# The input x loaded in two transfers, one for each sequence, with the first fillers and statistics tied to the first

## The chip, the cores and the metric

The kernel runs on all 8 NeuronCores of one Trainium2 chip. Each core computes its own 2 of the 16 sequences and holds all the weights, and the cores exchange nothing. The metric is the device time of the slowest core in microseconds (us); smaller is better. A profile shows one execution; its span runs from a core's first instruction to its last.

## The reference, cut to what matters

One decoder layer in float32 with three pre-norm residual branches, on x of shape (16, 256, 128) and a context of shape (16, 64, 128):

```
x = x + self_attention(layernorm(x))          # 16 heads of 8, causal softmax, a layernorm inside, Wo
x = x + cross_attention(context, layernorm(x))# one head of 128 over 64 context rows
x = x + mixture(layernorm(x))                 # 8 experts, 128 -> 512 -> 128, relu; gates by 1.5-entmax
```

What stands at the start of it, and so around the change, is the first layernorm: for each of the 256 tokens of a sequence the mean and variance over 128 features, then (x - mean) / sqrt(var + 1e-5), then the queries and keys of 16 heads.

## The kernel before, in words

A core has 512 tokens, in four tiles of 128 tokens: tiles 0 and 1 are its first sequence (b = 0), tiles 2 and 3 its second (b = 1). `x_t` holds them with the tokens of a tile on the partitions, [128, 4, 128] in float32, 256 KB. Most matrix products are made of two halves: a weight or an activation is split into a high part, made by ScalarE (ACT), and the rest, made by VectorE (DVE) or GpSimd (POOL), and three products are summed in PSUM.

The work of each engine is a list written out by hand (PE_ORDER, ACT_ORDER, DVE_ORDER, POOL_ORDER, SP_ORDER), a step being a name and a number such as `T.0`. An engine goes through its list in order, and each step waits on semaphores for what it reads. A step that waits holds back everything behind it on its engine.

The start of the lists, which the change touches:

- SP issues loads in this order: x (line 339), the parameters from W_V on (`par`, 411 KB, line 340), the context (line 341), then the expert weights w1 and w2 in four pieces each of 512 KB (lines 343 and 345). ACT issues the query and key weights (the first 128 KB of the parameters, line 816) and two small rows.
- DVE: `S.0 S.1 N.0 wqk.0 T.0 lok.0 N.1 QK.0 ...`. S.b is the statistics of sequence b (lines 986 to 992), N.b the normalised rows (line 998), wqk.0 the rest of the query and key weights (line 1005), T.0 the rest of the transposed rows `z` (line 1049). S.0 and S.1 wait for x.
- POOL: `R.0 R.1 lift.0 ...`; R.b raises var + eps to the power -1/2 (line 439).
- ACT: `wqk.0 tilt.0 w4.0 T.0 ...`. wqk.0 waits for the query and key weights, tilt.0 (line 839) and w4.0 (line 828) for `par`; T.0 (line 861) is the high half of `z`. Behind them come parts of queries and keys (QK), and among these w1.2 and w2.1 (lines 917 and 922), the high halves of expert weights; w1.2 waits for the second piece of w1, w2.1 for the first piece of w2. Behind w2.1 stand w1.0, T.1, V.0, w1.1, w1.3, w1.7 and more weights.
- POOL makes rests of expert weights too (lines 444 and 450), each after ACT's high half.
- PE starts with fillers, products of zeros with 512 columns (line 794) that no one reads: 10 before x, 1 after x, 2 after the first variance, 2 after the first inverse deviation, and as many more as a step's `+n` says. Then it transposes the normalised rows (T.0, line 533) and makes the queries and keys (lines 509, 510 and 513).

In PE's list a filler count is set so that PE has something to do while it would wait; the fillers of T.0 are `T.0@w+1`, those of QK.0 `QK.0@y+4`.

Of the kernel before, what the change touches and what calls it, by code (L numbers as in the profile page):

```python
# [32 lines left out]
B, S, E = 16 // CORES, 256, 128  # L33
# [117 lines left out]
def bass_decoder_layer(nc, x, ctx_t, params, rows, w1, w2, out):  # L151
    ctx = ExitStack()
    with ctx:
        def sb(name, shape, dt=F32):
            return ctx.enter_context(nc.sbuf_tensor(name, shape, dt))

        def sem(name):
            return ctx.enter_context(nc.semaphore(name))


        par = sb("par", [P, N_PARAMS])
        row = sb("row", [1, N_ROWS])
# [40 lines left out]
        x_t, ln, x1, x2 = (sb(n, [P, NT, E]) for n in ("x_t", "ln", "x1", "x2"))  # L203
# [7 lines left out]
        with nc.sbuf_tensor("stacks", [P, 2, NG, TOK], F32R) as stacks:  # L211
# [29 lines left out]
            | {"m": psum[:, 6, :], "y": psum[:, 7, :]}  # L241


        x_loaded, wqk_loaded, par_loaded, row_loaded, c_loaded = (
            sem(f"{n}_loaded") for n in ("x", "wqk", "par", "row", "c"))
        w1_loaded, w2_loaded = ([sem(f"{n}_loaded_{k}") for k in range(4)] for n in ("w1", "w2"))

        ident_made, mask_base, causal_made = sem("ident_made"), sem("mask_base"), sem("causal_made")
# [34 lines left out]
        def words(ap):  # L283
            return ap.bitcast(F32)
# [5 lines left out]
        def drained(eng, name, n):  # L290

            eng.wait_ge(free[BANK[name, n]], fill(name, n) + 1)
# [18 lines left out]
        def tokens(b):  # L311
            return slice(b * S, (b + 1) * S)

        def tiles(b):
            return range(2 * b, 2 * b + 2)
# [10 lines left out]
        def norm_input(which):  # L326
            return (x_t, att, x1, x2)[which]
# [8 lines left out]

        @block.sync
        def _(sp):
            sp.dma_start(x_t[:, :, :], x).then_inc(x_loaded, 16)
            sp.dma_start(par[:, W_V:N_PARAMS], params[:, W_V:N_PARAMS]).then_inc(par_loaded, 16)  # L340
            sp.dma_start(c_t[:, :], ctx_t).then_inc(c_loaded, 16)
            for k in range(4):
                sp.dma_start(w1_in[:, 2 * k:2 * k + 2, :], w1[:, 2 * k:2 * k + 2, :]).then_inc(w1_loaded[k], 16)
            for k in range(4):
                sp.dma_start(w2_in[:, 8 * k:8 * k + 8, :], w2[:, 8 * k:8 * k + 8, :]).then_inc(w2_loaded[k], 16)

            def maxima(n):

                b, pair = divmod(n, 2)
                drained(sp, "MT", n)  # L350
                at = 2 * ROWS * pair + 3
                sp.dma_start(words(stacks[at:at + ROWS + 1:ROWS, 0, :, tokens(b)]), words(nm[:, pair, tokens(b)]))\
                  .then_inc(nm_stacked[n], 16)

            def spread_gates(b):
                drained(sp, "GT", b)
                t = tokens(b)
                for e in range(NE):
                    sp.dma_start(gate_b[:, e, t], gT[e:P:NE, t].unsqueeze(1).to_broadcast([P // NE, NE, S]))\
                      .then_inc(g_spread[b][e], 16)  # L360

            for name, n, _, _ in SP_STEPS:
                {"MT": maxima, "GT": spread_gates}[name](n)


            for b in range(B):
                if b < B - 1:
                    sp.wait_ge(summed, len(UNITS) - B + b + 1)
                else:
                    sp.wait_ge(last_summed, 1)  # L370
                sp.dma_start(out[:, tokens(b)], acc[:, tokens(b)]).then_inc(stored, 16)
            sp.wait_ge(stored, 16 * B)

        @block.gpsimd
        def _(pool):
# [23 lines left out]
            def masks(_):  # L399

                pool.memset(v_t[:, :, :, :], 0.0).then_inc(heads_base, 1)
                pool.wait_ge(heads_base, 1)
                pool.memset(v_t[:, :, :, D:D + 1], 1.0).then_inc(const_made, 1)
                pool.memset(cp[:, :, :], 0.0).then_inc(const_made, 1)
# [8 lines left out]
            def four_weights(_):  # L413
                pool.wait_ge(w4_hi, 1)
                pool.tensor_tensor(w4[:, 1, :], par[:, W_V:W_V + 4 * P], w4[:, 0, :], ALU.subtract).then_inc(w4_made, 1)

            def lift_of_wo(_):
                pool.wait_ge(par_loaded, 16)
                pool.tensor_scalar(lift[:, :], par[:, GAMMA:GAMMA + 1], -1.0 / P, None, ALU.mult).then_inc(lift_made, 1)
# [86 lines left out]
        def _(pe):  # L506
# [284 lines left out]
            def keep_warm(b, times):  # L791

                for _ in range(times):
                    pe.matmul(one[b], idle_bf[:, 0:P], idle_bf[:, :], start=True, stop=True)  # L794
# [2 lines left out]

            first = BANK["T", 0]
            keep_warm(first, 10)
            pe.wait_ge(x_loaded, 16)  # L800
            keep_warm(first, 1)
            pe.wait_ge(var_made[0], 1)
            keep_warm(first, 2)
# [161 lines left out]
        def _(dve):  # L965
            steps_done = [0]

            def mark(ins):
                steps_done[0] += 1
                ins.then_inc(dve_step, 1)  # L970

            def settle():
                dve.wait_ge(dve_step, steps_done[0])
# [4 lines left out]
            def statistics(n):  # L978
                which, b = divmod(n, 2)
                src = norm_input(which)  # L980
                if which == 0:
                    dve.wait_ge(x_loaded, 16)
                if which > 0:
                    drained(dve, ("BT", "WO", "XO")[which - 1], b)
                for k in tiles(b):
                    mark(dve.bn_stats(st6[:, which, k, :], src[:, k, :]))
                for at, k in enumerate(tiles(b)):
                    dve.wait_ge(dve_step, steps_done[0] - 1)
                    mark(dve.bn_aggr(mv[:, which, k, :], st6[:, which, k, :]))
                settle()  # L990
                k = slice(2 * b, 2 * b + 2)
                dve.tensor_scalar(var_eps[:, which, k], mv[:, which, k, 1], LN_EPS, None, ALU.add).then_inc(var_made[b], 1)  # L992
# [204 lines left out]
            def unit_weighed(u):  # L1197
# [16 lines left out]
                if u > 0:  # L1214
                    dve.wait_ge(summed, u)
                dve.tensor_tensor(acc[:, t], acc[:, t], y, ALU.add).then_inc(summed, 1)

            parts = {"S": statistics, "N": normalise, "wqk": query_key_weights, "wr": router_weights,
                     "gwo": lifted_wo, "bwo": residual_base, "T": norm_lo, "lok": max_rows_of_keys,
                     "w1": w1_rest, "w2": w2_rest, "QK": part_stacked,  # L1220
# [64 lines left out]
```

## Time and profile before

| what | value |
|---|---|
| time, median of 3 runs | 119.59 us (119.41 to 122.28) |
| the profiled execution's own time | 119.21 us |
| its span, slowest core (core 1) | 117.5 us; the eight cores 116.4 to 117.5 us |
| busy share of the span: PE, DVE, ACT, POOL | 94%, 74%, 69%, 40% |
| chain that ended last, by engine | PE 65%, DVE 15%, ACT 9%, DMA 4%, issue 3%, POOL 1% |
| in that chain, the transfer of x | 4% |
| x from issue to landing, 256 KB | 4.5 us |
| `par` from issue to landing: 411 KB (SP), 128 KB (ACT) | 5.4 us, 4.7 us |
| a 512 KB piece of w1 or w2 from issue to landing | 11.5 us |

The profiled execution lies 0.38 us below the median of the runs. Shares of busy time are means over the whole span; PE's includes the fillers. In the rows below, a timeline's line gives the start and the time of a stretch of like instructions in us from the span's start, the engine (SPq and ACTq are the engines' queues, where transfers are issued), the line of the kernel, the operation, output and inputs with shapes, the number of instructions, and in brackets how long the engine sat idle before them and what ended that.

### The profile page before, as it was taken

Reading aid. Unit: us, or ns where it says so; the run is one execution under the profiler, and the core shown is the slowest. Engines: PE = TensorE matmul, PEld = TensorE weight load, DVE = VectorE, ACT = ScalarE, POOL = GpSimd, SP = SyncE. Lnnn points to the kernel's source line nnn. Section 1 sums busy time; section 2 is a strip of 40 time slices with the busy share of each in tenths; the row PEclk is TensorE's granted clock in tenths of the full one; section 3 lists DMA queues with packets and bytes.
Section 4 is the critical chain, followed back from the end, with each engine's and each line's share of the span. In section 5 each row is a group of like instructions: output and inputs, shape, how many; then the busy total and the mean of one; then the engine's idle time right before and its main releaser. Section 6 shows DMA issues by size and latency. Waiting matters only on the chain.

```text
span 117.5 us, 2598 instructions; the slowest of 8 cores (116.4 to 117.5 us)
## 1 busy us (share of the span) xinstructions
PE 110.2 (94%) x825; PEld 83.0 (71%) x825; DVE 87.3 (74%) x228; ACT 81.3 (69%) x184; POOL 47.3 (40%) x89
## 2 busy tenths in 40 slices
PE   5989999989899999998999899999999999999980
PEld 1239565776556666666569699999988888888970
DVE  1198799996997225645879679978977789799882
ACT  2377509989724849923217979689989768999850
POOL 7260972799994403193323762038810000000000
PEclk9999999999999999999999999999999999999999
DMA  2999996000000000000000000461003610000011
GB/s 48 229 245 314 317 342 240 2 6 3 6 2 1 3 8 0 0 0 6 0 0 0 0 0 6 128 204 29 8 0 115 205 37 0 0 0 6 3 44 45
DMA packets 4519, 7.63 MB, mean 65 GB/s; under 512 B 633, under 2 KB 3226, under 8 KB 4506
## 3 DMA queue, kind: packets, MB, share of 16 engines
q1 hardware_dynamic: 4216, 7.34, 21.2%
q10 hardware_dynamic: 290, 0.13, 0.5%
q8 instruction: 7, 0.11, 0.4%
q14 instruction: 6, 0.05, 0.2%
HBM read 5.08 MB, written 0.26 MB: 45 GB/s over the span
## 4 chain that ended last, share of the span: by engine, by line
PE 65%; DVE 15%; ACT 9%; DMA 4%; issue 3%; POOL 1%; ACTq 0%; DVEq 0%
PE psum L509 8%; PE psum L513 7%; PE psum L510 7%; PE psum L771 6%; DVE negmax L1085 6%; PE psum L769 6%; PE psum L768 6%; PE psum L631 5%; PE psum L794 4%; DMA x_t<-x 4%; PE psum L608 4%; PE psum L533 3%; PE psum L601 2%; ACT prob L890 2%; ACT h_f L943 2%
## 5 line engine op out<-in xcount | busy, mean ns | idle before, releaser
L942 ACT ACTIVATE h_hi<-psum,par 128x256 fp32r<-128x256 f32 (+1 forms) x40 | 22.1, 552 | 7.7 <-PE psum L513 4.0
L943 ACT ACTIVATE h_f<-psum,par 128x256 f32<-128x256 f32 (+1 forms) x48 | 26.3, 561 | 0.6 <-PE psum L513 0.6
L1158 DVE TENSOR_TENSOR h_lo<-h_f,h_hi 128x256 fp32r<-128x256 f32 (+1 forms) x48 | 23.2, 509 | 4.3 <-ACT h_f L943 3.4
L794 PE MATMUL psum<-idle_bf 128*128 128x512 bf16 x59 | 20.4, 430 | 2.3 <-DVE idle_bf L975 1.2
L509 PE MATMUL psum<-f_t,w_lo 128*128 128x256 f32 (+1 forms) x48 | 16.6, 346 | 0.0
L771 PE MATMUL psum<-h_lo,w_hi 128*128 128x256 f32 (+1 forms) x48 | 15.6, 324 | 0.2 <-DVE h_lo L1158 0.2
L1085 DVE TENSOR_REDUCE negmax<-psum 128x4 f32<-128x1024 f32 (+1 forms) x12 | 14.1, 1216 | 2.1 <-PE psum L581 2.1
L768 PE MATMUL psum<-h_hi,w_lo 128*128 128x256 f32 (+1 forms) x48 | 15.6, 325 | 0.0
L890 ACT ACTIVATE prob<-psum 128x768 f32<-128x768 f32 x16 | 12.5, 817 | 4.3 <-PE psum L608 4.2
L769 PE MATMUL psum<-h_hi,w_hi 128*128 128x256 f32 (+1 forms) x48 | 15.3, 318 | 0.0
L510 PE MATMUL psum<-f_t,w_hi 128*128 128x256 f32 (+1 forms) x48 | 15.3, 318 | 0.0
L513 PE MATMUL psum<-f_t,w_hi 128*128 128x256 f32 (+1 forms) x48 | 15.3, 318 | 0.0
L794 PEld LDWEIGHTS psum<-idle_bf 128*128 128x128 bf16 x59 | 5.6, 105 | 8.9 <-issue 2.4
L439 POOL TENSOR_TENSOR rstd<-var_eps,minus_half 128x2 f32<-128x2 f32 x8 | 5.7, 714 | 11.9 <-DVE var_eps L992 11.8
L444 POOL TENSOR_TENSOR w_lo<-w_in,w_hi 128x512 fp32r<-128x512 f32 x7 | 8.9, 1280 | 3.6 <-ACT w_hi L917 3.6
L771 PEld LDWEIGHTS psum<-h_lo,w_hi 128*128 128x128 f32 x48 | 9.0, 188 | 1.3 <-DVE h_lo L1158 0.6
L510 PEld LDWEIGHTS psum<-f_t,w_hi 128*128 128x128 f32 x48 | 9.0, 188 | 0.9
L509 PEld LDWEIGHTS psum<-f_t,w_lo 128*128 128x128 f32 x48 | 9.1, 190 | 0.8
L768 PEld LDWEIGHTS psum<-h_hi,w_lo 128*128 128x128 f32 x48 | 9.1, 189 | 0.7
L769 PEld LDWEIGHTS psum<-h_hi,w_hi 128*128 128x128 f32 x48 | 9.0, 188 | 0.7
L513 PEld LDWEIGHTS psum<-f_t,w_hi 128*128 128x128 f32 x48 | 9.0, 188 | 0.7
L450 POOL TENSOR_TENSOR w_lo<-w_in,w_hi 128x512 fp32r<-128x512 f32 x7 | 8.8, 1273 | 0.0
(210 smaller groups left out, 233.0 us busy)
## 6 DMA issues: line engine op xcount, KB each, us to landing
w_in<-w SPq DMA_DIRECT2D x8, 512.0 KB, 11.5
gate_b<-gT SPq DMA_DIRECT2D x16, 128.0 KB, 2.4
par<-params SPq DMA_DIRECT2D x1, 411.0 KB, 5.4
x_t<-x SPq DMA_DIRECT2D x1, 256.0 KB, 4.5
out<-acc SPq DMA_DIRECT2D x2, 128.0 KB, 1.7
par<-params ACTq DMA_DIRECT2D x1, 128.0 KB, 4.7
c_t<-ctx_t SPq DMA_DIRECT2D x1, 64.0 KB, 5.7
stacks<-nm SPq DMA_DIRECT2D x4, 8.0 KB
```

What stands on the lines that cost most here:

```text
L509: pe.matmul(dst, w[1], m[0], start=start, stop=False)
L510: pe.matmul(dst, w[0], m[0], start=False, stop=False)
L513: return pe.matmul(dst, w[0], m[1], start=False, stop=stop)
L768: pe.matmul(dst, w2_lo[:, k, :], h_hi[:, c % HB, t], start=(fb == 0), stop=False)
L769: pe.matmul(dst, w2_hi[:, k, :], h_hi[:, c % HB, t], start=False, stop=False)
L771: last = pe.matmul(dst, w2_hi[:, k, :], h_lo[:, c % HB, t], start=False, stop=(fb == FB - 1))
L794: pe.matmul(one[b], idle_bf[:, 0:P], idle_bf[:, :], start=True, stop=True)
L890: act.activation(pair_of_heads(n), wide[BANK["SC", n]][:, :, 0:3 * P], ACT.Exp)\
L942: act.activation(h_hi[:, c % HB, t], src, ACT.Relu, bias=bias).then_inc(hhi_made[True], 1)
L943: act.activation(h_f[:, c % HB, t], src, ACT.Relu, bias=bias).then_inc(free[BANK["F1", c]], 1)
L1085: dve.tensor_reduce(negmax[:, tile, :].rearrange("p (j g) -> p j g", g=NG)[:, j:j + 2, gs], wide[BANK["MAX", n]].rearrange("p j (g s) -> p ...
L1158: dve.tensor_tensor(h_lo[:, c % HB, t], h_f[:, c % HB, t], h_hi[:, c % HB, t], ALU.subtract)\
```

## The change

x is issued as two transfers on SP's queue, one for the two tiles of each sequence, each with its own semaphore. PE's eleventh filler waits for the first, DVE's statistics of a sequence for that sequence's own. Nothing else is edited; no later step waits for x itself.

```
-        x_loaded, wqk_loaded, par_loaded, row_loaded, c_loaded = (
-            sem(f"{n}_loaded") for n in ("x", "wqk", "par", "row", "c"))
+        x_loaded = [sem(f"x_loaded_{b}") for b in range(B)]
+        wqk_loaded, par_loaded, row_loaded, c_loaded = (
+            sem(f"{n}_loaded") for n in ("wqk", "par", "row", "c"))
...
-            sp.dma_start(x_t[:, :, :], x).then_inc(x_loaded, 16)
+            for b in range(B):
+                sp.dma_start(x_t[:, 2 * b:2 * b + 2, :], x[:, 2 * b:2 * b + 2, :]).then_inc(x_loaded[b], 16)
...
             keep_warm(first, 10)
-            pe.wait_ge(x_loaded, 16)
+            pe.wait_ge(x_loaded[0], 16)
             keep_warm(first, 1)
...
                 if which == 0:
-                    dve.wait_ge(x_loaded, 16)
+                    dve.wait_ge(x_loaded[b], 16)
```

## Rows read from the trace of the kernel before

**Rows 1.** Spans and granted clock of the cores: core, us, share of full clock

```profile
core 1: 117.5 us, clock 1.000
...
core 3: 116.4 us, clock 0.995
...
core 5: 117.4 us, clock 0.994
...
core 7: 117.5 us, clock 1.000
```

**Rows 2.** Chain of waits of core 1, in order of time: start us, us, what

```profile
0.79 4.51 DMA x_t<-x
...
7.10 0.82 PE psum L794 x3
```

**Rows 3.** Timeline of core 1, the first 9 us

```profile
0.79 0.39 SPq L339 DMA_DIRECT2D x_t<-x  x1
...
1.24 0.41 SPq L340 DMA_DIRECT2D par<-params  x1
...
1.24 4.87 PE L794 MATMUL psum<-idle_bf 128*128 128x512 bf16 x11 [1.24 <-DVE idle_bf L975]
...
5.33 0.49 DVE L986 BATCH_NORM_STATS2 st<-x_t 128x6 f32<-128x128 f32 x2 [4.01 <-DMA x_t<-x]
...
6.14 0.48 DVE L986 BATCH_NORM_STATS2 st<-x_t 128x6 f32<-128x128 f32 x2
...
6.69 0.31 ACT L839 ACTIVATE level_q<-par 128x128 f32<-128x128 f32 x1 [0.23 <-DMA par<-params]
...
7.08 0.60 DVE L998 TENSOR_SCALAR ln<-x_t,mv,rstd 128x128 f32<-128x128 f32 x2
...
8.18 0.39 ACT L861 ACTIVATE z<-psum 128x256 fp32r<-128x256 f32 x1 [0.56 <-PE psum L533]
```

**Rows 4.** Timelines of core 1 by engine, 11 to 25 us

```profile
11.95 0.63 ACT L917 ACTIVATE w_hi<-w_in 128x512 fp32r<-128x512 f32 x1
...
17.45 0.63 ACT L922 ACTIVATE w_hi<-w_in 128x512 fp32r<-128x512 f32 x1 [4.02 <-DMA w_in<-w]
...
19.04 1.67 ACT L917 ACTIVATE w_hi<-w_in 128x512 fp32r<-128x512 f32 x3
...
23.03 1.28 POOL L444 TENSOR_TENSOR w_lo<-w_in,w_hi 128x512 fp32r<-128x512 f32 x1 [0.77 <-ACT w_hi L917]
...
24.26 0.28 DVE L1039 SCALAR_TENSOR_TENSOR kp<-psum,kp 128x128 fp32r<-128x128 f32 x1
```

**Rows 5.** Timeline of ACT on core 5, the weights that it waits for

```profile
12.38 0.63 ACT L917 ACTIVATE w_hi<-w_in 128x512 fp32r<-128x512 f32 x1 [0.67 <-DMA w_in<-w]
17.20 0.63 ACT L922 ACTIVATE w_hi<-w_in 128x512 fp32r<-128x512 f32 x1 [3.47 <-DMA w_in<-w]
...
18.81 1.66 ACT L917 ACTIVATE w_hi<-w_in 128x512 fp32r<-128x512 f32 x3
```

**Rows 6.** Timelines of DVE and ACT on core 7, the core where x came last

```profile
5.93 0.49 DVE L986 BATCH_NORM_STATS2 st<-x_t 128x6 f32<-128x128 f32 x2 [4.62 <-DMA x_t<-x]
...
8.78 0.39 ACT L861 ACTIVATE z<-psum 128x256 fp32r<-128x256 f32 x1 [0.80 <-PE psum L533]
...
12.50 0.64 ACT L917 ACTIVATE w_hi<-w_in 128x512 fp32r<-128x512 f32 x1
16.85 0.63 ACT L922 ACTIVATE w_hi<-w_in 128x512 fp32r<-128x512 f32 x1 [2.81 <-DMA w_in<-w]
...
19.00 1.66 ACT L917 ACTIVATE w_hi<-w_in 128x512 fp32r<-128x512 f32 x3
```

**Rows 7.** Page of core 1: DMA share by slice; queue's packets, MB, share; issues

```profile
DMA  2999996000000000000000000461003610000011
...
q1 hardware_dynamic: 4216, 7.34, 21.2%
...
w_in<-w SPq DMA_DIRECT2D x8, 512.0 KB, 11.5
```

## The prediction

> **What bounds the kernel now.** I first compare the cores [rows 1]: the time is that of the slowest, the granted clock is within 0.6% of full on them, and 1.1 us separate core 3 from cores 1 and 7. All cores run the same lists, so the difference has to come from waits for memory. Then the chain of waits of core 1: it begins with the transfer of x, 4.51 us [rows 2]. Read alone, this says that whatever x gains, the kernel gains. The chain keeps one releaser at each step, though, so I follow the timelines to the places where a second wait ends close behind.
>
> On core 1 x lands at about 5.3, S.0 follows at once, S.1 at 6.14 and N.0 at 7.08 [rows 3]. ACT's z (T.0) starts at 8.18 after an idle 0.56 ended by PE's transposes: ACT had been free from about 7.62, having waited for `par` until 6.69. So at z x can give at most 0.56 on core 1, and 0.80 on core 7 [rows 3, 6]. After that `par` (or the query and key weights) holds ACT.
>
> The next gate is further on. ACT's w1.2 needs the second piece of w1. On core 5, whose x was not late, ACT sat idle 0.67 and began w1.2 at 12.38, when the piece had landed; on core 1 it began at 11.95 with no wait, on core 7 at 12.50 [rows 4 to 6]. Then w2.1 needs the first piece of w2, and there every one of the three cores waits: 4.02, 3.47 and 2.81, to 17.45, 17.20 and 16.85 [rows 4 to 6].
>
> What follows is fixed in length. From w2.1 to the run of three w1 pieces that starts with w1.1 core 1 takes 19.04 - 17.45 = 1.59; there it goes without a pause. On core 5 this run starts 18.81 - 12.38 = 6.43 after w1.2, on core 7 19.00 - 12.50 = 6.50. For core 5 the other sum gives 17.20 + 1.59 = 18.79, the same; for core 7 it gives 18.44, so there w1.2 decided. The start of w1.1 is thus the later of w2.1 + 1.59 and w1.2 + 6.43 to 6.50. From it the weights go on through ACT to POOL, whose piece at 23.03 was released by ACT and ends as DVE gets to kp, at 24.26 on core 1 [rows 4]. And the span follows w1.1: 117.5 - 19.04 = 98.5 on core 1, 117.4 - 18.81 = 98.6 on core 5, 117.5 - 19.00 = 98.5 on core 7 [rows 1, 4 to 6].
>
> So two kinds of core end last: core 7, by its late x, and core 1, by the landing of w2's first piece; core 5, by weights as well, is 0.1 behind. Where weights decide, x is hidden.
>
> **The change part by part.**
>
> *The first half of x.* It has half the bytes and the same place at the head of SP's queue. Its landing isn't in the trace; it is bounded by the landing of the whole, 5.33 on core 1 (no gain), and by half of the 4.51 after the issue at 0.79, so 3.0 [rows 2, 3]. I take 3.5, nearer the second, because nothing stands ahead of it.
>
> *The second half and DVE's new wait.* S.1 now waits for the second half, and behind S.1 on DVE stand N.0, wqk.0 and T.0, for which PE waits with the transposes and QK.0. So N.0 hangs on the second half after all. Between S.1's start and N.0's lie 7.08 - 6.14 = 0.94, between S.0's and S.1's 0.81 [rows 3]. If the second half lands when the whole did, N.0 comes 0.81 earlier, at 6.27 on core 1; if it lands later by the whole spacing of two issues on SP's queue, 1.24 - 0.79 = 0.45, it still gains 0.36. I take 0.81: the bytes in front of it are the same. R.0 on POOL moves ahead of N.0 with S.0 and no longer matters; R.1 follows S.1 as before.
>
> *PE's fillers.* On core 1 eleven took 4.87 from 1.24, so the wait for x hardly delayed them; they end at 6.1 either way. Five more stand before T.0, two of which waited for the variance and two for R.0. A filler of the eleven took 0.44 on average, one of the three at 7.10 took 0.27, and z began 8.18 - 7.10 = 1.08 after those three did [rows 2, 3]. With no wait left, the three begin two fillers after 6.1, at 6.6 to 7.0 by the two prices, and z at 7.7 to 8.1. So PE's fillers take over most of what x gives back. I take the middle, z at 7.9: 0.3 earlier on core 1.
>
> *Where that goes.* On core 1 w1.2 would be asked for at 11.65 and gets its piece at 11.95 at the latest. Either way w1.1 waits for w2.1: 17.45 + 1.59 = 19.04, as before. Gain 0; even a z later by 0.3 would be covered, since 12.25 + 6.50 = 18.75. On core 5 the gain is 0: w1.2 waits for its piece today. On core 7 w1.2 can move by 0.80 to 11.70, and w1.1 to the later of 18.20 and 18.44: gain 0.56, to a span of 116.9. The slowest core is then core 1 alone, at 117.5. The cover that hides a gain of x is the weights' stream; if that landed earlier by itself, the gain would show.
>
> *What is moved on the queues.* `par`, the context and the eight weight pieces are each issued one transfer later on SP's queue, 0.45. A piece takes 11.5 us to land and the DMA engines are busy for at least nine tenths of slices 2 to 6, from 2.9 to 17.6 us [rows 7]: the queue is a backlog, and an issue 0.45 later joins it further back without being served later. Bounds 0 and 0.45; I take 0, since the wait is so much longer than the spacing. The backlog itself grows by 128 packets, 8 for each of 16 engines. Its mean packet takes 0.212 x 117.5 us x 16 / 4216 = 95 ns [rows 1, 7], so 8 cost at most 0.76 and at least 0, for the bytes stay the same; a halved packet is nearer to no cost, I take 0.1. It goes straight to w2.1 of core 1.
>
> *The sum.* 0 from x on the slowest core, 0 from issuing, +0.1 from packets: 119.21 + 0.1 = 119.31 for an execution like the profiled one. The other two runs below 120 were 119.41 and 119.59, so the mean of the three is 119.40, and I predict 119.40 + 0.1 = **119.5**.
>
> **The rivals.**
>
> *The cores with late x set the time, and the gain shows* (chance 0.20). The profiled execution has two cores at 117.5 and one of them by x. If in most executions a late x is the worst thing that happens, as on core 7, the next ones come up: 117.4 for core 5, so -0.1, and, were all cores as undisturbed as core 3, 116.4, so -1.1 [rows 1]. In between I take -0.4: 119.1. For it speaks core 7; against it cores 1 and 5, where weights decide. It asks that w2's first piece lands before 17.2 on every core.
>
> *The weights come later, and the kernel gets slower* (chance 0.15). Place: w2.1 and w1.2 on ACT. If the issue order sets when a piece is served, each comes 0.45 later, and with the upper packet price 1.21. It decides from the first tenth of a microsecond on core 1, where w2.1 has no slack, and on core 5, where neither gate has. Time: 119.4 + 0.45 + 0.1 = about 120.0, at the far end 120.6. The busy DMA engines [rows 7] speak against it; for it speaks that every piece behind x is on one queue. The Trainium skill, DMA: Bandwidth & Descriptors, Rules for kernel authors, tells the author to merge many small transfers into one large one, which is a rule against this change and would put the time on this rival's side. The trace of before, with x in one transfer, doesn't show whether it holds here; its 11.5 us landings leave it the price of the extra packets.
>
> *The change doesn't do what it says* (chance 0.05). The first half lands no earlier than the whole, since both halves share the engines, and S.1 ahead of N.0 does the rest. Then z stays where it is and the time is the forecast's without a changed start: 119.5.
>
> **How the numbers follow.** The forecast, weights hiding the gain, has 0.60 and spans +-0.3, what the runs below 120 differ by. The range goes down to 118.8, which takes in the gain rival up to -0.6, and up to 120.2, which takes the slower rival past its middle; about 0.05 is left out on either side of these, and 0.05 for a run like the 122.28 shown. About 2% (2.4 us) is what a measurement of this kernel can tell from no change. All cases together lie within -1.1 and +1.2, so within 2% has 0.95; faster by more would need more than core 3 shows, 0.02; slower by more a run like 122.28 as the median, 0.03.
>
> **What the changed kernel's profile would show.** The first statistics on DVE at 3.3 to 4 on all cores, with a new idle time before S.1 ended by the DMA of x; N.0 about 0.94 after S.1's start; z between 7.6 and 8.2 on all cores; a wait for w_in before w1.2 on most cores, and before w2.1 on all, with w2.1 still at 16.3 to 17.5; the run at w1.1 still 98.5 before the end. The forecast is wrong if w2.1 starts later than 17.6 on the slowest core (the slower rival), or if no core's w1.1 starts after 18.8 (the gain rival); if the first statistics stay behind 4.5 on late cores, the change doesn't do what it says.

## The result, and the profile after

The change makes the kernel slower: 121.47 us median (120.45 to 122.30, 4 runs) against 119.50 us for the kernel before on the same chip. The ratio is 1.014, with a 95% interval of 1.010 to 1.019; ratios leave out slow executions, here 122.28 us of the kernel before and 122.30 us of the changed one. At 119.4 us for the kernel before this is 1.7 us (1.2 to 2.2). 119.5 us was predicted, at most 120.2.

In the profiled execution of the changed kernel cores 3 and 4 had a mean granted clock of 0.986, so the timelines below are read on core 7; a second profiled execution (the first experiment below) had 0.995 or more on every core and shows the same late `par`. Spans by core, as in [rows 1]:

```profile
core 2: 118.9 us, clock 0.999
...
core 4: 120.6 us, clock 0.986
core 5: 117.0 us, clock 1.000
...
core 7: 118.4 us, clock 1.000
```

Core 7 took 117.5 us before and takes 118.4 us now, at the same full clock; core 5 even gained a little, 117.0 us after 117.4. The page of the changed kernel (its slowest core, 4) says what came in place of x in the chain: DMA share by slice, the loading queue, the chain of waits by engine, and the issues, the parameters' among them, with the median time from issue to landing.

```profile
DMA  2989995000000000000000000275002830000011
...
q1 hardware_dynamic: 4360, 7.34, 21.7%
...
PE 68%; ACT 10%; DVE 10%; DMA 7%; issue 2%; SPq 1%; ACTq 0%; DVEq 0%
...
w_in<-w SPq DMA_DIRECT2D x8, 512.0 KB, 12.0
...
par<-params SPq DMA_DIRECT2D x1, 411.0 KB, 8.0
x_t<-x SPq DMA_DIRECT2D x2, 128.0 KB, 2.9
```

A half of x takes 2.9 us to land, where the whole took 4.5. But `par` takes 8.0 us, where it took 5.4 on the slowest core of before. The 144 further packets on q1 move no further bytes: 7.34 MB, as in [rows 7]. Lines of the kernel are two higher after the change. The timeline of core 7, to be held against [rows 6]:

```profile
0.80 0.86 SPq L341 DMA_DIRECT2D x_t<-x  x2
...
1.70 0.43 SPq L342 DMA_DIRECT2D par<-params  x1
...
3.59 0.48 DVE L988 BATCH_NORM_STATS2 st<-x_t 128x6 f32<-128x128 f32 x2 [2.27 <-DMA x_t<-x]
...
4.41 0.48 DVE L988 BATCH_NORM_STATS2 st<-x_t 128x6 f32<-128x128 f32 x2
...
8.84 0.31 ACT L841 ACTIVATE level_q<-par 128x128 f32<-128x128 f32 x1 [4.12 <-DMA par<-params]
9.68 0.36 ACT L863 ACTIVATE z<-psum 128x256 fp32r<-128x256 f32 x1
...
13.38 0.64 ACT L919 ACTIVATE w_hi<-w_in 128x512 fp32r<-128x512 f32 x1
...
15.60 4.61 DVE L1087 TENSOR_REDUCE negmax<-psum 128x4 f32<-128x1024 f32 x4
...
17.51 0.63 ACT L924 ACTIVATE w_hi<-w_in 128x512 fp32r<-128x512 f32 x1 [2.58 <-DMA w_in<-w]
...
19.88 1.66 ACT L919 ACTIVATE w_hi<-w_in 128x512 fp32r<-128x512 f32 x3
```

Statistics start 2.3 us earlier, at 3.59 instead of 5.93. ACT's first work on `par` (the tilt, L841) starts at 8.84; it was 7.06 in the trace of before. From there everything is later by one amount: z 9.68 instead of 8.78, w1.2 13.38 instead of 12.50, the start of w1.1's run 19.88 instead of 19.00 [rows 6], the end by 0.9. The tilt and w4.0 take 0.84 (9.68 - 8.84), so z starts at the later of the tilt + 0.84 and what x allows. Before, x left `par` a slack of 0.9 on this core; `par` came 1.8 later, which used the slack up and cost as much again.

The chain of waits of the same core names it:

```profile
1.70 7.13 DMA par<-params
8.82 0.02 issue
8.84 0.03 ACT level_q L841
...
9.77 0.28 ACT z L863
```

In the place of x's 5.12 us that began this core's chain before there stands now `par`, 7.13 us. On the eight cores the tilt began at 6.2 to 7.1 us before, at 6.8 to 9.7 after; on five of the eight it is later than 7.5. The time is that of the slowest of eight, so one late core is enough. Which one it is changes: core 4, 2, 0 and 7 in the four runs.

### The profile page after: what moved, and what is told of

Same layout as the page of the kernel before. It is cut to its first block, busy times and chain, and to the rows that moved or that the text cites. A ratio compares the mean times of both kernels' runs of the same rounds, so it can differ in the third digit from the quotient of the medians.

```text
span 120.6 us, 2592 instructions; the slowest of 8 cores (117.0 to 120.6 us)
## 1 busy us (share of the span) xinstructions
PE 110.1 (91%) x818; PEld 84.3 (70%) x825; DVE 86.7 (72%) x228; ACT 81.6 (68%) x184; POOL 47.2 (39%) x89
## 3 DMA queue, kind: packets, MB, share of 16 engines
q1 hardware_dynamic: 4360, 7.34, 21.7%
## 4 chain that ended last, share of the span: by engine, by line
PE 68%; ACT 10%; DVE 10%; DMA 7%; issue 2%; SPq 1%; ACTq 0%; DVEq 0%
PE psum L511 9%; PE psum L515 8%; PE psum L512 8%; DMA par<-params 7%; PE psum L773 6%; PE psum L770 6%; PE psum L771 6%; PE psum L796 4%; DVE negmax L1087 4%; PE psum L633 4%; PE psum L610 3%; PE psum L535 3%; PE psum L603 2%; ACT prob L892 2%; ACT h_f L945 2%
## 5 line engine op out<-in xcount | busy, mean ns | idle before, releaser
L796 PE MATMUL psum<-idle_bf 128*128 128x512 bf16 x52 | 18.1, 445 | 2.3 <-DVE idle_bf L977 1.2
L1087 DVE TENSOR_REDUCE negmax<-psum 128x4 f32<-128x1024 f32 (+1 forms) x12 | 14.1, 1216 | 2.1 <-PE psum L583 2.1
L446 POOL TENSOR_TENSOR w_lo<-w_in,w_hi 128x512 fp32r<-128x512 f32 x7 | 8.9, 1282 | 3.8 <-ACT w_hi L919 3.8
L511 PE MATMUL psum<-z,wst 128*128 128x256 f32 x16 | 6.2, 391 | 2.9 <-ACT z L863 2.9
## 6 DMA issues: line engine op xcount, KB each, us to landing
gate_b<-gT SPq DMA_DIRECT2D x16, 128.0 KB, 2.5
x_t<-x SPq DMA_DIRECT2D x2, 128.0 KB, 2.9
out<-acc SPq DMA_DIRECT2D x2, 128.0 KB, 1.7
par<-params ACTq DMA_DIRECT2D x1, 128.0 KB, 3.1
```

The costliest lines, as they stand in the source:

```text
L511: pe.matmul(dst, w[1], m[0], start=start, stop=False)
L1087: dve.tensor_reduce(negmax[:, tile, :].rearrange("p (j g) -> p j g", g=NG)[:, j:j + 2, gs], wide[BANK["MAX", n]].rearrange("p j (g s) -> p ...
```

## The experiments

Three questions: is it the earlier start or `par` that costs the time; what makes `par` late; and does the end really hang on the weights, as the prediction's sum had it. All ratios are against the kernel before, run with them on the same chip. Where `par` landed is read from the start of ACT's tilt, in one profiled execution of each. x0 and x1 are the halves of x, w_qk the query and key weights.

| kernel | ahead of `par` on SP's queue | tilt starts, eight cores | later than 7.5 us | ratio (95%) |
|---|---|---|---|---|
| before | x | 6.2 to 7.1 | 0 | 1 |
| changed | x0, x1 | 6.8 to 9.7 | 5 | 1.014 (1.010 to 1.019) |
| changed, again | x0, x1 | 6.6 to 9.3 | 5 | 1.014 (1.008 to 1.020) |
| split, old start | x0, x1 | 6.0 to 8.6 | 4 | 1.018 (1.011 to 1.025) |
| 64 bytes ahead | x, one row | 5.9 to 8.5 | 2 | 1.003 (1.001 to 1.005) |
| halved rows, one transfer | x | 6.7 to 7.4 | 0 | 1.000 (0.998 to 1.003) |
| four parts | x in four | 6.9 to 8.5 | 4 | 1.012 (1.009 to 1.015) |
| 8 KB ahead, 128 partitions | x, small | 7.3 to 8.5 | 5 | 1.012 (1.007 to 1.017) |
| context ahead | x, context | 6.5 to 8.8 | 5 | 1.008 (1.003 to 1.012) |
| `par` between the halves | x0 | 6.6 to 7.3 | 0 | 1.000 (0.998 to 1.003) |
| second half on ACT | x0 | 7.4 to 8.0 | 6 | 1.016 (1.010 to 1.022) |
| `par` on ACT | none (w_qk on ACT's) | 7.1 to 8.1 | 5 | 1.017 (1.011 to 1.023) |
| weights held back | x0, x1 | 6.3 to 7.9 | 3 | 1.082 (1.077 to 1.086) |

**The changed kernel again**, unedited.

> The changed kernel once more, unedited, beside the runs of this call on one chip: the loss of 1.0 to 1.9% again, with the parameters past 8 us on two to five of the eight cores and clear scatter from run to run. If it is within 0.5% here, the loss hangs on the chip and the runs without the tiny transfer say little.

1.014 again, on another chip. Spans 116.6 to 118.9 at granted clocks of 0.995 and more; core 4, the slowest, had its tilt at 9.29. The 1.4 us by which it exceeds the 117.5 of before [rows 1] is what the times differ by (medians 120.90 and 119.54 us).

**Split, but the old start.** PE's eleventh filler and the statistics wait for both halves:

```
-            pe.wait_ge(x_loaded[0], 16)
+            for b in range(B):
+                pe.wait_ge(x_loaded[b], 16)
...
-                    dve.wait_ge(x_loaded[b], 16)
+                    for half in range(B):
+                        dve.wait_ge(x_loaded[half], 16)
```

> x still goes in two transfers, but PE's eleventh filler and the first statistics wait for both, as they waited for the whole x before. Theory A (the second transfer ahead of the parameters on SP's queue makes the parameters and the weights behind them late): nothing improves, the parameters (tilt, ACT) still arrive after 7.3 us on several cores (6.2 to 7.1 before, 6.7 to 9.7 in the changed kernel) and the ratio to the kernel before is 1.01 to 1.02. Theory B (the earlier start of the first sequence is what disturbs the order of the work): back to the kernel before, ratio 0.997 to 1.003, parameters at 6.2 to 7.1 us.

The loss stays whole, 1.018, so it doesn't come from the earlier start. Core 3 of it:

```profile
0.79 0.86 SPq L341 DMA_DIRECT2D x_t<-x  x2
1.69 0.43 SPq L342 DMA_DIRECT2D par<-params  x1
...
4.01 0.49 DVE L990 BATCH_NORM_STATS2 st<-x_t 128x6 f32<-128x128 f32 x2 [2.69 <-DMA x_t<-x]
...
8.57 0.31 ACT L842 ACTIVATE level_q<-par 128x128 f32<-128x128 f32 x1 [3.96 <-DMA par<-params]
```

Both halves are there by 4.01, and `par` 4.5 us later. What the changed queue delivers late is `par`, whatever x's readers do.

Core 7 of the same execution shows a second price of a late `par`. Its tilt starts earlier (8.37) and its z too (9.19, on core 3 at 9.40), and yet it ends 1.2 us later, 119.3 against 118.1. PE had used up its fillers at 7.9 and sat idle for 1.75 us until it had z; on core 3 that idle time is 1.00. In the kernel before, PE of core 7 is busy for all of 8 to 10 us. PE by stretches, core 7 and then core 3: busy us, granted clock, DMA share, GB/s.

```profile
8.00:10.00 2.00, 0.39 (x2) 1.00 0.96 313
10.00:12.00 2.00, 2.00 (x11) 0.70 1.00 324
12.00:14.00 2.00, 2.00 (x10) 0.50 0.96 324
14.00:16.00 2.00, 1.94 (x15) 0.94 1.03 344
...
8.00:10.00 2.00, 1.00 (x5) 1.00 0.99 298
10.00:12.00 2.00, 2.00 (x15) 1.00 1.03 354
12.00:14.00 2.00, 1.97 (x15) 1.00 0.98 334
```

On core 7 the clock falls to 0.50, the 1.2 GHz level, for about 3 us, and DVE's four maxima start 1.2 us later than on core 3 (16.56 and 15.32). Not every such wait is followed by a fall: on core 2 of the changed kernel PE is busy for 0.29 of the same 2 us, and the clock stays at 1.00. In 7 of the 12 executions of the changed kernel, its repetition and this one, the core that ended last had a mean granted clock of 0.984 to 0.986; these took 121.0 to 122.3 us, the other five 120.5 to 120.9. Of 96 executions of the kernel before, 2 ended on a core between 0.97 and 0.99 (22 had a core that fell below 0.97, which none of the 12 did). So here the late `par` cost somewhat over 1 us by the wait alone, and about 1 us more where the clock fell behind it. That PE's idle time makes it fall is argued from these rows; it wasn't tried by itself.

**Only the later issue.** x whole, and one transfer of a 64-byte row ahead of `par`:

```
+            sp.dma_start(scrap[:, :], rows[0:1, 0:16]).then_inc(scrap_loaded, 16)
             sp.dma_start(par[:, W_V:N_PARAMS], params[:, W_V:N_PARAMS]).then_inc(par_loaded, 16)
```

> x goes whole, and behind it, ahead of the parameters, SP issues one small transfer of 64 bytes that nothing uses: every later transfer is issued 0.45 us later, as in the changed kernel, with no more packets to speak of. Theory A1 (it is the place in the issue order): parameters after 7.3 us on several cores, ratio 1.01. Theory A2 (it is the halved rows, twice the packets of 1 KB): like the kernel before, ratio 0.997 to 1.004. Theory B says the same as A2.

`par` is issued at 1.70 on the odd cores, as late as in the changed kernel (1.70 on core 7), and at 1.60 on the even ones; the loss is 0.3%, with two late cores, one of each kind (8.49 and 7.93). The later issue is the smaller part.

**Only the smaller rows.** x in one transfer, of 256 rows of 1 KB instead of 128 of 2 KB (x laid out for it in memory):

```
-            sp.dma_start(x_t[:, :, :], x).then_inc(x_loaded, 16)
+            sp.dma_start(x_t[:, :, :].rearrange("p (b k) e -> p b (k e)", b=B),
+                         x.rearrange("b p k e -> p b (k e)")).then_inc(x_loaded, 16)
```

> x goes in one transfer, but lies in memory as two blocks, one for each sequence, so that it moves in 256 rows of 1 KB instead of 128 of 2 KB; issue order and waits are those of the kernel before. Theory A2 (packets): parameters after 7.3 us on several cores, ratio 1.01 or more. Theory A1 (issue) and theory B: like the kernel before, ratio 0.997 to 1.004.

No difference, and no late core: halving the rows costs between -0.2% and +0.3%. In the two runs below with SP's queue as before and ACT's order changed after the tilt, the tilt starts at 7.4 at the latest as well.

**Four transfers**, one for each tile of 128 tokens:

```
+            for k in range(NT):
+                sp.dma_start(x_t[:, k, :], x[:, k, :]).then_inc(x_loaded[k], 16)
```

> x goes in four transfers, one for each tile of 128 tokens, in rows of 512 bytes; the statistics of a sequence and PE's eleventh filler wait for its two tiles. Theory A: more of the same, the parameters later still (median over the cores past 8 us, 7.3 in the changed kernel) and the ratio 1.02 to 1.04. Theory B: as in the changed kernel, 1.01 to 1.02, since the first sequence starts at the same time.

1.012, where more than the split's loss was expected. Two more transfers ahead of `par` than in the split make it no worse, so the cost doesn't add up transfer by transfer.

**A small transfer that fills 128 partitions.** As the 64-byte row, but 128 x 64 bytes:

```
+            sp.dma_start(scrap[:, :], params[:, 0:16]).then_inc(scrap_loaded, 16)
             sp.dma_start(par[:, W_V:N_PARAMS], params[:, W_V:N_PARAMS]).then_inc(par_loaded, 16)
```

> The kernel before, x whole, with one transfer of 128 partitions x 64 bytes on SP between x and the parameters: the parameters are third on the queue, 8 KB more are moved, and no half of x exists. Theory "place on the queue": the tilt is late on several cores (7.5 to 9 us), ratio 1.006 to 1.015. Theory "bytes or halves of x": as the one-row transfer of 64 bytes, ratio 1.000 to 1.004, tilt at most late on two cores.

1.012, nearly the whole loss, with x whole and 8 KB more in all. Core 3:

```profile
0.79 0.39 SPq L341 DMA_DIRECT2D x_t<-x  x1
1.24 0.41 SPq L342 DMA_DIRECT2D scrap<-params  x1
1.69 0.43 SPq L343 DMA_DIRECT2D par<-params  x1
...
8.52 0.31 ACT L843 ACTIVATE level_q<-par 128x128 f32<-128x128 f32 x1 [3.17 <-DMA par<-params]
```

On this core `par` is issued at 1.69, within 0.01 us of the kernel with the 64-byte row. With the transfer ahead covering all 128 partitions the ratio is 1.012 and not 1.003. So neither the halves of x nor many bytes are needed; one more transfer of the full width ahead of the parameters is enough. The tilts differ less than the times: the latest is 8.52 here and 8.49 there, on five and two late cores. What differs most is the clock: in all four executions here the core that ended last had 0.986, and the cores at full clock ended by 118.2 to 118.7 us, where the kernel before took 117.8 to 119.0 beside it; with the 64-byte row one execution of ten had a core at 0.986 (and two had one at 0.94).

**The context ahead of the parameters**, two lines of SP exchanged, x whole, nothing added:

```
-            sp.dma_start(par[:, W_V:N_PARAMS], params[:, W_V:N_PARAMS]).then_inc(par_loaded, 16)
             sp.dma_start(c_t[:, :], ctx_t).then_inc(c_loaded, 16)
+            sp.dma_start(par[:, W_V:N_PARAMS], params[:, W_V:N_PARAMS]).then_inc(par_loaded, 16)
```

> The kernel before, with x whole, but SP issues the context (64 KB, all partitions) ahead of the parameters: the parameters become the third transfer over all partitions on SP's queue, as in the changed kernel, with no more transfers and no more packets in all. Theory A1' (the third full transfer on the queue is the one that is held up, whatever the first two carry): parameters past 8 us on two cores or more, ratio 1.008 to 1.02. Theory A2' (it takes the halves of x, 256 rows ahead of the parameters): parameters by 7.4 us on all cores, ratio 0.998 to 1.004.

1.008, with `par` third on the queue and no transfer more than before. The 64 KB of the context now stand ahead of it. About half of the loss comes with that exchange alone, though the two intervals overlap.

**The parameters between the halves.** SP issues x0, `par`, x1; on DVE what the first sequence needs stands ahead of S.1:

```
-S.0 S.1 N.0 wqk.0 T.0 lok.0 N.1 QK.0 QK.3
+S.0 N.0 wqk.0 T.0 lok.0 S.1 QK.0 N.1 QK.3
```

> The changed kernel with SP's order first half, parameters, second half, and the first sequence's statistics, N.0 and what follows it on VectorE ahead of S.1. Theory "place on the queue": the tilt by 7.1 us on every core, w1.1 at 18 to 19 us, ratio 0.997 to 1.004; S.1 lands later than in the changed kernel (5 to 6.5 us). Theory "an extra full transfer anywhere": tilt 7.5 to 9.5 us on several cores, ratio 1.010 to 1.017.

The same transfers as in the changed kernel, and the loss is gone: 1.000. The tilt starts between 6.6 and 7.3 on every core (7.1 had been expected as the latest). Core 0:

```profile
0.80 0.39 SPq L340 DMA_DIRECT2D x_t<-x  x1
1.25 0.41 SPq L341 DMA_DIRECT2D par<-params  x1
1.70 0.43 SPq L342 DMA_DIRECT2D x_t<-x  x1
...
7.25 0.31 ACT L841 ACTIVATE level_q<-par 128x128 f32<-128x128 f32 x1 [1.90 <-DMA par<-params]
```

So the price was what the parameters' place on the queue cost. The order on DVE was changed with it and not tried alone, but the tilt waits for `par` and not for DVE. Nothing is gained either: x1, behind `par`, lands only at 7.1 to 8.2 (5 to 6.5 had been expected), and w2.1 comes at 17.0 to 18.6, later than the 16.2 to 17.5 of before; the first weights are issued at 2.65, as in the changed kernel, and half a us later than before.

**The second half of x on ACT's queue**, right behind w_qk, so that SP has x0 and then `par`:

```
+            act.dma_start(x_t[:, 2:4, :], x[:, 2:4, :]).then_inc(x_loaded[1], 16)
```

> The changed kernel, but the second half of x is issued by ScalarE right behind w_qk; SP issues the first half, then the parameters, which so are second on its queue as before. The same transfers and packets as the changed kernel. Theory "place on the queue": the tilt starts by about 7.2 us on every core, w1.1 falls back to 18 to 19 us, ratio to the kernel before 0.998 to 1.004. Theory "an extra full transfer, wherever it is issued": the tilt starts at 7.5 to 9.5 us on several cores as in the changed kernel (6.6 to 9.3), ratio 1.010 to 1.017. Under both, the second half may land later than in the changed kernel (S.1 at 4.3 to 5.3 us there), which costs nothing before about 6 us.

1.016. Neither theory's tilt came: 7.4 to 8.0, on all cores alike. S.1 starts at 7.6 to 8.2, within 0.2 us of the tilt on each core, where 4.3 to 5.3 had been seen in the changed kernel, and now holds z itself (9.4 to 10.0). `par` is second on SP's queue here, issued at 1.24 as before, and late all the same: x1, issued on the other queue at 1.23, counts as well. A good place on its own queue is not enough. The Trainium skill, DMA: Bandwidth & Descriptors, Rules for kernel authors, says that spreading transfers over several issuing engines doesn't help bandwidth, as they share the same 16 DMA engines and interleave; this run agrees: nothing landed sooner for it, with the tilt at 7.4 to 8.0 and S.1 at 7.6 to 8.2.

**The parameters on ACT's queue**, behind w_qk:

```
-            sp.dma_start(par[:, W_V:N_PARAMS], params[:, W_V:N_PARAMS]).then_inc(par_loaded, 16)
...
+            act.dma_start(par[:, W_V:N_PARAMS], params[:, W_V:N_PARAMS]).then_inc(par_loaded, 16)
```

> The changed kernel, but ACT issues the parameters, right behind the query and key weights at 1.24 us, the time at which SP issued them before the change. Theory A1: parameters by 7.2 us on all cores and ratio 0.997 to 1.003. Theories C and D: parameters still past 8 us on some cores, ratio 1.01 to 1.02.

1.017. Here S.1 (up to 6.9) and w1.2 (12.9 to 14.9) are late as well, so it says little about `par` alone.

**The weights held back** until `par` is there:

```
+            sp.wait_ge(par_loaded, 16)
             for k in range(4):
                 sp.dma_start(w1_in[:, 2 * k:2 * k + 2, :], w1[:, 2 * k:2 * k + 2, :]).then_inc(w1_loaded[k], 16)
```

> The changed kernel, but SP issues the expert weights only when the parameters have landed, so that no piece of them can run on the DMA engines while parameters are under way. Theory D (the weights' packets overtake the parameters on the engines that are ahead and take the memory's rate from those behind): parameters by 6.8 us on all cores, but the weights' pieces about 1 us later, ratio 1.005 to 1.015. Theories A1 and C: parameters past 8 us on some cores as before the edit and the weights later still, ratio 1.02 to 1.04.

The latest tilt is 7.9, in one execution, instead of 9.7 and 9.3 in the two of the changed kernel: the weights' transfers, issued behind `par`, seem to be part of what makes it late. All the same it is 8% slower, because w1.2 then waits 3.2 to 3.7 us for its piece on six cores, and on these the clock falls. Core 4 by stretches: PE, PEld, DVE, ACT, POOL busy us, granted clock, DMA share, GB/s.

```profile
10.00:13.00 3.00, 2.94 (x23) 2.42 (x21) 2.27 (x5) 1.91 (x6) 1.35 (x2) 1.00 1.07 218
13.00:16.00 3.00, 0.69 (x7) 0.30 (x4) 0.00 (x0) 0.40 (x1) 2.94 (x5) 1.00 0.88 209
16.00:19.00 3.00, 1.44 (x5) 0.45 (x6) 2.37 (x4) 0.96 (x3) 0.94 (x3) 0.58 1.03 307
19.00:22.00 3.00, 3.00 (x18) 1.97 (x18) 1.42 (x3) 1.15 (x2) 0.00 (x0) 0.50 0.97 329
...
30.00:34.00 4.00, 4.00 (x20) 3.19 (x19) 2.44 (x7) 2.37 (x6) 2.32 (x2) 0.55 0.00 0
```

PE works 0.69 of 3 us from 13 on, and then runs at 0.50, the 1.2 GHz level, until after 30 us, although it is busy all of the 3 us from 19 on and of the 4 from 30 on. Span 128.0 us; on core 0 w1.2 waited 0.4, PE was busy 2.60 of the same 3 us, the clock stayed at 1.00, and the span is 119.3 us.

**The changed kernel without its smallest transfer.** ACT loads a column of 128 x 4 bytes, max_col; here it is a column of `par` instead, once with the split and once with x whole:

```
-            act.dma_start(max_col[:, :], rows[0:1, R_ONES:N_ROWS].rearrange("o (p e) -> (o p) e", e=1)).then_inc(max_col_loaded, 16)
...
-        + lo_rows + [L0_ffn_b1.reshape(NE * FB, P).T, L0_ffn_b2.T], axis=1)
+        + lo_rows + [L0_ffn_b1.reshape(NE * FB, P).T, L0_ffn_b2.T, column(max_rows)], axis=1)
```

> The changed kernel, but the column of 128 single numbers (max_col) that ACT loads in a transfer of 4 bytes for each partition now lies as one more column in the parameters, so that this transfer is gone. Theory C (the tiny transfer shares the DMA engines with the parameters once these start later, packet by packet, and holds them up): parameters land by 7.2 us on all cores and the ratio to the kernel before is at most 1.002. Theory A1 (the parameters' place in the issue order, whatever goes beside them): parameters past 8 us on some cores as in the changed kernel, ratio 1.01 to 1.02.

> The kernel before, with x whole, and the tiny transfer gone in the same way: the control for the run without it. Theory C: parameters by 6.9 us on all cores, ratio 0.993 to 1.000. Theory A1: no difference, 0.998 to 1.002, since the parameters were never late there.

1.003 (1.001 to 1.006) with the split and 1.002 (0.999 to 1.004) with x whole: the split then costs hardly anything. But the tilt of the profiled execution was still late on four cores, 8.49 at worst, against the 7.2 that had been expected. That execution took 125.75 us, with granted clocks of 0.945 on core 4 and 0.986 on core 3, and the other ten took 120.1 to 121.0, one of them with a core at 0.986; so its trace says little of theirs. How the loss went, and why 128 packets of 4 bytes matter, stays open.

**Freeing z from `par`.** ACT's tilt.0, w4.0 and wr.0 moved behind the first eight parts of queries and keys, with the split and with x whole:

```
-wqk.0 tilt.0 w4.0 T.0 wr.0 QK.0 QK.3 QK.6 QK.1 cT.0 QK.2 QK.4 w1.2 QK.7 QK.5 w2.1
+wqk.0 T.0 QK.0 QK.3 QK.6 QK.1 cT.0 QK.2 QK.4 w1.2 QK.7 QK.5 tilt.0 w4.0 wr.0 w2.1
```

> The changed kernel, but ACT does tilt.0, w4.0 and wr.0 (all that waits for the parameters) just ahead of w2.1, where it sat idle 3 to 4 us, instead of ahead of T.0. Theory P (the loss is the wait of T.0 behind the parameters on ACT, and nothing else): z at 7.0 to 7.6 us on all cores even where the parameters are late, ratio 0.996 to 1.003. Theory W (the weights' pieces themselves are late, and decide at w1.2 and w2.1): z early too, but w1.2 and w2.1 as late as in the changed kernel and ratio 1.008 to 1.015.

> The kernel before with the same order of ACT, as the control: the parameters were hardly a gate there (6.2 to 7.1 us), the weights decide on most cores. Both theories: ratio 0.994 to 1.001; z at 7.2 to 8.5 us, set by the landing of x.

With x whole 1.000 (0.996 to 1.004). With the split four of five executions had cores at granted clocks of 0.93 to 0.95 and took 125.4 to 126.8 us, so there is no ratio; the trace of the fifth (120.03 us) has z at 7.1 to 8.1 on every core, where the changed kernel has 7.6 to 10.5: `par` was the gate. What lies behind it then shows: on core 4 w1.2 starts at 13.38, after 1.49 of waiting for its piece, and the span is still 118.3. So on some cores the weights are late too.

**Does the end hang on the weights?** ACT waits 3 to 4 us ahead of w2.1. Here w1.0, w1.1 and w1.3 are put into that time, x whole:

```
-QK.7 QK.5 w2.1 w1.0 T.1 V.0 w1.1 w1.3 w1.7
+QK.7 QK.5 w1.0 w1.1 w1.3 w2.1 T.1 V.0 w1.7
```

> The kernel before with ScalarE's order changed alone: the passes w1.0, w1.1 and w1.3 stand ahead of w2.1, in the idle time ScalarE has while it waits for the second weights. If the span follows w1.1 plus 98.5 us, w1.1 comes up to 1.5 us earlier (17 us in place of 18 to 19) and the ratio is 0.988 to 0.996. If what follows is set by the arrival of the second weights instead (w2.1 itself, or the matrix products that read it), the ratio is 0.998 to 1.004, with the distance from w1.1 to the end grown by what w1.1 is earlier.

0.998 (0.994 to 1.001). w1.1 starts at 13.7 to 14.6 instead of 18.0 to 19.0, and the end doesn't follow. The distance of 98.5 was a mark of the end and not its cause. Core 3:

```profile
12.81 0.63 ACT L917 ACTIVATE w_hi<-w_in 128x512 fp32r<-128x512 f32 x1 [1.16 <-DMA w_in<-w]
13.35 0.82 ACT L873 ACTIVATE part_hi<-psum,max_col 128x256 fp32r<-128x256 f32 x2
...
15.02 4.61 DVE L1085 TENSOR_REDUCE negmax<-psum 128x4 f32<-128x1024 f32 x4
...
18.41 0.63 ACT L922 ACTIVATE w_hi<-w_in 128x512 fp32r<-128x512 f32 x1 [2.69 <-DMA w_in<-w]
```

w1.2 waits for its piece, the last two parts of queries and keys (L873) wait behind w1.2, and DVE's four maxima (L1085) for these. From the start of the maxima to the end it is 102.7 to 103.0 us on every core here. In the trace of before it is 102.7 to 102.9 on seven cores, and 103.3 on core 1, where w2.1 was latest: its gate is real too, and adds 0.6 there.

**Taking w1.2 out of the way**, x whole. The two parts go ahead of it, and T.1 ahead of w2.1:

```
-QK.4 w1.2 QK.7 QK.5 w2.1 w1.0 T.1 V.0 w1.1 w1.3 w1.7
+QK.4 QK.7 QK.5 w1.2 w1.0 w1.1 w1.3 T.1 w2.1 V.0 w1.7
```

> The kernel before, x whole, with ScalarE's order changed alone: QK.7 and QK.5 ahead of w1.2; then w1.2, w1.0, w1.1, w1.3, T.1, w2.1, V.0, w1.7. Theory "the end hangs on the last parts of queries and keys": they come 0.5 us earlier where w1.2 had its piece and up to 1.2 us where it waited for it, VectorE's maxima follow, the ratio is 0.990 to 0.997. Theory "the second weights decide, as the prediction said": w2.1 still starts at 16.2 to 18 us and the span does not move, ratio 0.998 to 1.003.

0.992 (0.990 to 0.995), 118.65 us median against 119.38: the fastest kernel of the study, faster than both. The maxima start at 13.3 to 14.0, before at 13.7 to 14.7, and the end keeps 102.8 to 103.0 from them. Core 3:

```profile
11.83 0.47 ACT L873 ACTIVATE part_hi<-psum,max_col 128x256 fp32r<-128x256 f32 x1 [0.29 <-PE psum L513]
12.49 0.47 ACT L873 ACTIVATE part_hi<-psum,max_col 128x256 fp32r<-128x256 f32 x1 [0.18 <-PE psum L513]
12.86 2.18 ACT L917 ACTIVATE w_hi<-w_in 128x512 fp32r<-128x512 f32 x4
...
13.52 4.69 DVE L1085 TENSOR_REDUCE negmax<-psum 128x4 f32<-128x1024 f32 x4
```

No part waits for a weight any more, and w1.2 finds its piece there. How much of the gain is T.1's new place wasn't tried by itself.

**The same order with the parameters between the halves:**

> The kernel with the parameters between the two halves of x (1.0004 before), with the same new order on ScalarE. If the first half's early landing is worth something once no weight stands ahead of the last queries and keys, it comes out 0.2 to 0.6 us below the kernel with x whole and this order, ratio to the kernel before 0.986 to 0.994; if the transposed rows start at 7.4 to 8.1 us as without the new order, set by the parameters, it comes out the same as that kernel within 0.3 us.

1.000 (0.997 to 1.002), 0.6 us above the kernel with x whole, where the same or less had been expected. z is earlier by little (7.4 to 7.8 against 7.5 to 8.2), and the maxima start later, at 14.1 to 14.5, not at 13.3 to 14.0. On DVE S.1, which runs only at 8.2 to 8.6, and N.1 now stand among the parts of queries and keys; that this is what delays the maxima wasn't tried by itself. The split was tried with four orders of the queues and gained in none.

## Why the prediction was wrong, point by point

- **The chain and its gates.** That x is hidden held. That z waits for `par` stood in the prediction, with core 1's and core 7's idle times of 0.56 and 0.80, but as what limits a gain. Nobody asked there how much later `par` may come: those same numbers were about its slack.
- **The first half of x.** 3.5 taken, between 3.0 and 5.33; S.0 starts at 3.5 to 4.5. In the middle 3.7, near the taken value; on two cores (4.4 and 4.5) later than the 4 that was given as a mark.
- **The second half.** It was taken to land when the whole had. It lands with the first: S.1 follows S.0 by 0.8 without a wait and starts at 4.3 to 5.3, where 6.14 and 6.75 stand in [rows 3] and before's trace of core 7. The new idle time before S.1 that was to show isn't there. Missed, on the good side, and worth nothing.
- **PE's fillers.** z at 7.9 taken. On the cores where `par` was in time, 1, 5 and 6, z starts at 7.6 to 8.0, but on 1 and 5 ACT went to it without a pause, so there the tilt and w4.0 set it, and not PE; only core 6, at 7.95 after a wait of 0.05, bears the step out. With z freed from `par` it starts at 7.1 to 8.1. Near, and hardly tested in the changed kernel.
- **What is moved on the queues.** This is the step that failed: "Bounds 0 and 0.45; I take 0". It argued only for the weights, which lie far back, and passed over the first transfer moved, `par`, whose reader had less than 1 us of slack. Measured, the tilt starts 1.3 us later in the middle of the eight cores (8.1 against 6.75) and 2.6 us later on the latest (9.7 against 7.1), and 1.1 and 2.2 us in the second profile; 0.45 was no bound. For the weights it wasn't one either: w2.1 starts 0.6 later in the middle (17.45 against 16.84). The later issue behind a 64-byte row costs 0.3%, a full-width transfer ahead 1.2% (the 8 KB), part of it by the clock that fell behind the late `par`, which the sum had no term for.
- **The packets, +0.1.** 144 more instead of 128; 128 more in one transfer of halved rows cost -0.2% to +0.3%, so between -0.26 and +0.35 us. Consistent.
- **The sum.** The start of w1.1's run as the later of w2.1 + 1.59 and w1.2 + 6.43 to 6.50 holds in the changed kernel on the six cores at full clock (core 7: 19.10 and 19.88, measured 19.88); on cores 3 and 4, where the clock fell, it is 0.4 to 0.7 later. The end is 98.4 to 98.6 after it on all eight. As arithmetic it was sound; as a cause it wasn't, since moving w1.1 moved nothing. The weight that counted was w1.2, by the parts of queries and keys behind it.
- **The rivals.** "The weights come later" named the sign, and its mark came true: w2.1 at 17.8 on the slowest core, 4, and at 18.6 on core 2, over the 17.6 it gave. Its mechanism is a part: w1.2 waits for its piece on five of the eight cores, where it was four before, and by up to 1.3 instead of 0.7; with z freed from `par` core 4 is as late as 118.3. Its price was too small, 120.0 to 120.6 for 121.1 (119.4 x 1.014), as it too left `par` out. The Trainium skill's rule beside it (DMA: Bandwidth & Descriptors, Rules for kernel authors: merge many small transfers into one) has the trace's agreement in direction, 1.014 for the split; the size of the rows isn't what costs (1.000), and with the parameters ahead of the second half the same two transfers cost nothing (1.000). "The gain shows" fell, and "doesn't do what it says" fell with S.0 at 3.5 to 4.5.

What stays open: why a transfer that comes third on the queue lands late, why on some cores only, what the 4-byte packets do to it, and when a late z is followed by a fall of the clock.

## What to carry to other kernels

Here a transfer put into a queue was paid by the next one behind it. So before anything else, look up who reads that one and how long its reader could have waited, and put the new transfer behind what is needed soonest. Then look at what PE does while that reader is late, for the clock can take as much again. A distance to the end that is constant on all cores shows a mark; only moving the thing itself shows a cause. Between an engine's passes on weights and the steps that the next engine waits for, the steps go first; here that order gave 0.8%, T.1's new place included, without a byte moved otherwise.

## What the runs showed of the hardware that was not expected

- What stands ahead of a transfer can decide more than its time of issue or its bytes: `par`, issued at 1.69 to 1.70 us behind a transfer of 8 KB over 128 partitions, was late on five cores, and issued at 1.60 to 1.70 behind one of 64 bytes in a row on two. Issued at 1.24, with x1 on the other queue at 1.23, it was late on six.
- The same load lands at very different times on the eight cores of one execution: with the tilt at 6.8 to 9.7 in the changed kernel, where before it was 6.2 to 7.1. With the split and the old start neighbouring cores (0 and 1, 2 and 3, and so on) were 1.2 to 2.6 us apart and the means of the pairs within 0.32, but in the two traces of the changed kernel these means are 1.7 and 0.9 apart, so no pairing is shown.
- Two halves of x are both there sooner than the one whole was: in the middle of the eight cores S.1 starts at 4.5 us instead of 5.3.
- A wait of PE of 1.75 us for z was followed by about 3 us at a granted clock of 0.50, the lower level, and the core ended 1.2 us after one whose `par` came 0.2 later but whose PE had waited 1.00.
- A weight's transfer later by 3 us was followed by a granted clock of 0.50 from about 16 to over 30 us on core 4, after PE had been nearly idle for 3 us. Six of the eight cores show it in their mean clock, 0.93 to 0.95. Core 4 took 128.0 us against 119.3 on core 0, far more than the wait.
